# Two projections of the last edge pass in one dense stage, and the second layer's product added onto its own row and bias

## The chip, the cores and the metric

The kernel runs on one core of a Trainium2 chip. The time is that of one execution on the device in microseconds, the median over the runs. The engines are TensorE (PE, with its weight loads as PEld), VectorE (DVE), ScalarE (ACT), GpSimd (POOL) and SyncE (SP, which here only issues DMA transfers). They run apart from each other and meet at semaphores.

## The reference, cut to what matters

Four graph layers over 6250 nodes of 128 features and 106250 edges, each of the form `x = x + layer(relu(layernorm(x)))`. The change touches the end of the second layer and the start of the fourth.

```python
# second layer, its end
h_neigh = segment_sum(weighted, dst)
sum_h = h_self + h_neigh
prod_h = h_self * h_neigh
return leaky_relu(sum_h + prod_h @ W2_w + W2_b, SLOPE)

# fourth layer
z = concatenate([x[dst], x[src], edge_attr])
gate = sigmoid(z @ W_f + b_f)
core = softplus(z @ W_s + b_s)
agg = segment_sum(gate * core, dst)
return x + agg          # here x is the normed h
```

The fourth layer's product over z is split: each node is projected once for its role as source (`weights["ts"]`, 128 to 256) and once as destination (`weights["td"]`, with the bias), and the edge's own part is projected in the edge pass.

## The kernel before

Nodes lie in on-chip memory as 52 blocks of 128 (`NB`), node in the partition and 128 features along it; 49 (`BLKS`) hold real nodes and three are padding. So a whole state is 128 x 6656 numbers, its live part 128 x 6272. `x_v` is the running state, `h_v` the normed one.

The program is a list of stages. Each is a block with a program for each engine, and a barrier ends it: no engine begins the next stage before all have ended this one, and a stage with stores also waits until they have landed. Inside a stage engines wait for semaphores alone, and each engine runs its instructions in the order in which they are written.

`dense` multiplies every block by a matrix. It takes 26 batches (`DBATCHES`) of two blocks (`DB`). In a batch ScalarE copies the two blocks into a staging buffer, TensorE transposes them into PSUM, ScalarE copies them back out, TensorE multiplies, and VectorE takes the product out of PSUM, adding the bias where there is one.
Around the change these stages follow each other. `f1` (`finish1`, a `by_node` stage) scales the neighbours' sum `message`, clears `prod` and sets its live part to `h * message`. `d1b` is the dense stage with `prod` in and `prod_w` out. `f1b` has four operations of VectorE. In a `by_node` stage each of VectorE's operations waits for the one before. `norm` follows.

The last layer begins with `norm`, then `d3s` (the source projection, stored as table `tab3`), `d3d` (the destination projection with its bias into `own_both`, no store), `f3` (`x = x + h`), `sort_edges` (which only reads a flag and jumps here, since the edges come in order) and `gated`, the pass over the edges. There GpSimd gathers rows of `tab3` (L1344) for 220 batches of four tiles of edges, TensorE projects, ScalarE computes the two functions and VectorE adds them into `sums`, which VectorE clears at the stage's start (L2170). VectorE's L2218 adds the gathered rows to the projections and so waits for the gathers.

Of the kernel before, what the change touches and what calls it, by code (L numbers as in the profile page):

```python
# [139 lines left out]
def gnn(nc, io, out):  # L140
    with ExitStack() as ctx:
# [8 lines left out]
        def sem(name):  # L150
            in_use.append(nc.alloc_semaphore(name=name))
            return in_use[-1]
# [15 lines left out]
        def blocks(slab, width=D, n=NB):  # L168
            return slab[:, 0:n * width].rearrange("p (b f) -> p b f", f=width)
# [1003 lines left out]

        def dense(tag, sources, mats, bias, width, target=None, target2=None, table=None, relu=False,
                  own_column=None, pool_program=None, when=None):

            staged, turned, copied = sem(f"{tag}_staged"), sem(f"{tag}_turned"), sem(f"{tag}_copied")
# [9 lines left out]
            with ExitStack() as local, nc.Block(no_gpsimd_drain=True) as block:  # L1189
# [52 lines left out]
                @block.vector  # L1242
                def _(dve):
                    def body(dve):
                        def step(q, r):
                            dve.wait_ge(produced, q + 1)
                            if target is None and past(q, 2):
# [2 lines left out]
                                      [(target[:, bass.ds(q * DB, DB), :], 0, width)] if target2 is None else  # L1250
                                      [(t[:, bass.ds(q * DB, DB), :], i * D, D) for i, t in enumerate((target, target2))])
                            for dst, at, w in halves:
                                if bias is None:
                                    last = dve.tensor_copy(dst, op[r][:, :, at:at + w])
                                else:
                                    last = dve.tensor_tensor(dst, op[r][:, :, at:at + w],
                                                             bias[:, at:at + w].unsqueeze(1).to_broadcast([P, DB, w]),
                                                             ALU.add)
# [14 lines left out]
                if table is not None:  # L1273
# [3 lines left out]
                    def _(sp):  # L1277
# [9 lines left out]

                        only(when, sp, body)

        def gathers(pool, tag, sources, freed, ring=RING):

# [806 lines left out]
        def gated(tag, table, edge_t, sorted_t, own_both, sums):  # L2099
# [29 lines left out]
            with ExitStack() as local, nc.Block(no_gpsimd_drain=True) as block:  # L2129
# [37 lines left out]

                @block.vector
                def _(dve):
                    dve.memset(sums, 0.0).then_inc(cleared, 1)  # L2170
                    dve.tensor_copy(lo_pairs, by_dst["lo"][:, :].unsqueeze(2).to_broadcast([P, TILES, 2])
                                    ).then_inc(cleared, 1)
                    dve.wait_ge(cleared, 2)
                    load = BlockWords(nc, dve, by_dst["words"], 5)

                    def numbers(s):
# [198 lines left out]
        def finish1(dve, link):  # L2375
# [6 lines left out]
            link(dve.reciprocal(node[:, 3, :], node[:, 3, :]))  # L2382
            link(dve.tensor_tensor(node[:, 3, :], node[:, 3, :], node[:, 2, :], ALU.mult))
            link(dve.tensor_tensor(message, message, spread_out(node[:, 3, :]), ALU.mult))
            link(dve.memset(prod, 0.0))
            link(dve.tensor_tensor(live(prod), live(h_v), message, ALU.mult))

        def overall_max(pool):
# [23 lines left out]

        chain_of_f1[0] = diff
        by_node("f1", finish1_wrapped, pool_program=overall_max, act_program=exp_scale)
        prod_w = blocks(slab_b)
        dense("d1b", [prod], [weights["l1w2"]], biases["l1w2"], D, target=prod_w)

        def finish1b(dve, link):
            link(dve.tensor_tensor(message, message, live(h_v), ALU.add))
            link(dve.tensor_tensor(message, message, live(prod_w), ALU.add))  # L2420
            link(dve.scalar_tensor_tensor(message, message, SLOPE, message, ALU.mult, ALU.max))
            link(dve.tensor_tensor(live(x_v), live(x_v), message, ALU.add))

        by_node("f1b", finish1b)

# [16 lines left out]

        norm("n3")
        dense("d3s", [h_v], [weights["ts"]], None, 2 * D, table=tab3)
        own_both = blocks(slab_ab, 2 * D)
        dense("d3d", [h_v], [weights["td"]], biases["td"], 2 * D, target=own_both)
        by_node("f3", lambda dve, link: link(dve.tensor_tensor(x_v, x_v, h_v, ALU.add)))
        sort_edges("se", io["edge"], sorted_edge_t)
        gated("g3", tab3, io["edge_t"], sorted_edge_t, own_both, sums2)  # L2450

# [49 lines left out]
```

## Time and profile before

| what | value |
|---|---|
| median of 3 runs | 5964.64 us (5964.01 to 5971.37) |
| the profiled execution's own time | 5964.3 us |
| its span in the profile | 5962.4 us |
| TensorE busy | 4503.8 us, 76% |
| VectorE busy | 3448.4 us, 58% |
| ScalarE busy | 2778.0 us, 47% |
| GpSimd busy | 2986.5 us, 50% |
| mean granted clock of TensorE | 0.932 |

The busy shares are means over stages which differ: the second layer's end lies at 3003 to 3084 us of the span, the last layer's dense stages at 4656 to 4743 us, and the pass over its edges from there to 5941 us. What a change in one of them is worth is read from the rows of that stretch.

### The profile page before, as it was taken

What the parts mean: (1) busy time and instruction counts of PE and PEld (TensorE: products, weight loads), DVE (VectorE), ACT (ScalarE), POOL (GpSimd) and SP (SyncE); (2) the same over time, 40 slices, a digit from 0 to 9 for tenths busy, and PEclk for the clock granted to TensorE, in tenths of its full rate; (3) what the DMA queues carried; (4) which work ended last, traced back from release to release, by engine and by line L of the source; (5) the groups of instructions that cost most, each with busy time, mean ns of one, the idle gap of its engine ahead of it and who ended that gap; (6) DMA issues with size and microseconds to landing.
All of it is one profiled execution on the core that took longest, in us unless ns stands there. A gap on an engine that the chain in (4) does not pass through costs nothing. (4 is left out here: it accounts for less than half of the span.)

```text
span 5962.4 us, 120969 instructions
## 1 busy us (share of the span) xinstructions
PE 4503.8 (76%) x30367; PEld 3532.9 (59%) x30529; DVE 3448.4 (58%) x12716; ACT 2778.0 (47%) x5787; POOL 2986.5 (50%) x3092
## 2 busy tenths in 40 slices
PE   0114777777754877777739999999998599999997
PEld 0014777777743877777725555444444477777776
DVE  8613555555566766666677777100000577787777
ACT  4012444444432544444426666100000388888887
POOL 1776777777735777777700000000000177777775
PEclk9977999999976999999969999999999799999998
DMA  1011222222232222222202333555555255555554
GB/s 37 14 31 37 55 54 54 54 54 54 54 27 57 55 54 54 54 54 54 54 2 112 143 137 149 196 191 205 193 190 176 68 147 148 147 149 148 147 148 129
DMA packets 313904, 579.20 MB, mean 97 GB/s; under 512 B 73023, under 2 KB 218384, under 8 KB 313520
## 3 DMA queue, kind: packets, MB, share of 16 engines
q1 hardware_dynamic: 203328, 333.09, 16.9%
q0 software_dynamic: 110192, 242.20, 16.8%
q14 instruction: 290, 2.38, 0.1%
q8 instruction: 94, 1.54, 0.1%
HBM read 473.50 MB, written 102.37 MB: 97 GB/s over the span
## 5 line engine op out<-in xcount | busy, mean ns | idle before, releaser
L1344 POOL DMA_INDIRECT rings<-tab,stage_idx x2720 | 2658.2, 977 | 848.5 <-issue 814.9
L1935 PE MATMUL bs_a<-rings,slab_ab 128*128 128x512 bf16 (+1 forms) x3728 | 1070.9, 370 | 18.0 <-DMA rings<-adjacency 11.9
L1649 ACT ACTIVATE slab_ab<-a_x 128x512 f32<-128x512 f32 x460 | 274.6, 597 | 1445.9 <-PE a_x L1617 1377.9
L1329 POOL COPY stage_idx<-dst_idx 128x40 int32 (+1 forms) x44 | 16.7, 380 | 1751.5 <-POOLq L2051 1735.6
L1556 DVE SCALAR_TENSOR_TENSOR slab_acc<-slab_acc,slab_ab,a_o 128x129 f32 x1840 | 638.6, 347 | 401.7 <-PE a_o L1635 317.9
L1615 PE MATMUL a_x<-quarter,rings 128*128 128x128 f32 x3680 | 855.7, 316 | 0.0
L1614 PE MATMUL a_x<-far_bf,slab_ab 128*128 128x128 bf16 x1840 | 416.2, 226 | 529.6 <-issue 296.0
L1617 PE MATMUL a_x<-own,quarter 128*128 x3680 | 751.3, 288 | 0.0
L1935 PE MATMUL bs_a<-rings,slab_h 128*128 128x512 bf16 (+1 forms) x1844 | 678.8, 370 | 7.4 <-DMA rings<-adjacency 6.3
L1615 PEld LDWEIGHTS a_x<-quarter,rings 128*128 128x128 f32 x3680 | 592.5, 203 | 25.5
L1617 PEld LDWEIGHTS a_x<-own,quarter 128*128 128x128 f32 x3680 | 594.6, 203 | 0.1
L1658 ACT ACTIVATE slab_ab<-slab_ab 128x128 f32<-128x128 f32 x1840 | 583.3, 390 | 10.3 <-DVE slab_ab L1590 8.7
L1935 PEld LDWEIGHTS bs_a<-rings,slab_ab 128*128 128x128 bf16 x3822 | 373.1, 99 | 351.8 <-issue 11.0
L1614 PEld LDWEIGHTS a_x<-far_bf,slab_ab 128*128 128x128 bf16 x1840 | 189.1, 103 | 599.0 <-issue 510.0
L2245 PE MATMUL g_z<-w_edge,rings 128*128 128x256 f32 x1760 | 540.8, 389 | 0.3 <-ACT slab_h L2275 0.3
L2247 PE MATMUL g_z<-slab_ab,slab_h 128*128 x1760 | 525.5, 380 | 0.0
L1635 PE MATMUL a_o<-rings,slab_ab 128*128 128x129 f32 x3680 | 492.6, 277 | 0.2 <-DVE slab_acc L1556 0.2
L1891 DVE TENSOR_TENSOR spare<-w_l,late 128x1024 bf16<-128x1024 bf16 x637 | 425.9, 690 | 108.0 <-PE bs_c L1951 95.5
L1994 ACT ACTIVATE rings<-bs_c 128x512 bf16<-128x512 f32 (+1 forms) x637 | 364.5, 573 | 205.4 <-PE bs_c L1951 187.5
L1635 PEld LDWEIGHTS a_o<-rings,slab_ab 128*128 128x128 f32 x3680 | 454.7, 194 | 0.4 <-issue 0.4
L1575 DVE CUSTOM_DVE_ANT_0 slab_ab<-a_x,slab_ab 128x128 f32<-128x128 f32 x1840 | 422.1, 285 | 14.6 <-ACT slab_ab L1649 14.6
L2218 DVE TENSOR_TENSOR slab_h<-g_z,rings 128x1024 f32<-128x1024 f32 x220 | 269.4, 1225 | 233.5 <-DMA rings<-tab,stage_idx 197.2
(419 smaller groups left out, 7463.6 us busy)
## 6 DMA issues: line engine op xcount, KB each, us to landing
rings<-adjacency SPq DMA_DIRECT2D x182, 896.0 KB
adjacency<-rings SPq DMA_DIRECT2D x91, 896.0 KB, 3.5
rings<-in_edge_t SPq DMA_DIRECT2D x880, 64.0 KB
rings<-tab,stage_idx POOLq DMA_INDIRECT x2720
tab<-rings SPq DMA_DIRECT2D x52, 131.0 KB
tab<-rings SPq DMA_DIRECT2D x26, 256.0 KB, 2.1
grouped<-slab_acc POOLq DMA_INDIRECT x245
out<-slab_x SPq DMA_DIRECT2D x1, 3072.0 KB
```

What stands on the lines that cost most here:

```text
L1344: pool.indirect_dma_start(out=place[:, slot, k, :], out_offset=None, in_=table, in_offset=bass.IndirectOffsetOnAxis(ap=stage_idx[:, half * ...
L1556: dve.scalar_tensor_tensor(acc, acc, decay[(rr - 4) % 5][:, k:k + 1], op[r][:, k, 0:D + 1], ALU.mult, ALU.add).then_inc(merged, 1)
L1575: last = dve.tensor_tensor_reduce(out=score[c][:, k, :], in0=xp[c][:, k, :], in1=score[c][:, k, :], scale=1.0, scalar=FLOOR, op0=ALU.add, ...
L1614: pe.matmul(xp[r][:, k, :], mask[r][:, k, :], far_bf[:], start=True, stop=False)
L1615: pe.matmul(xp[r][:, k, :], ring[:, rr, k, D + 1:D + 2].to_broadcast([P, P]), quarter[:], start=False, stop=False)
L1617: last = pe.matmul(xp[r][:, k, :], quarter[:], own[:, bass.ds(block_of[k], 1)].to_broadcast([P, P]), start=False, stop=True)
L1635: last = pe.matmul(op[c][:, k, 0:D + 1], prob_t[c][:, k, :], ring[:, (rr - 3) % ARING, k, 0:D + 1], start=True, stop=True)
L1658: act.activation(prob[c][:, k, :], score[c][:, k, :], ACT.Exp, bias=minus[c][:, k:k + 1], scale=1.0 - SLOPE)
L1891: dve.tensor_tensor(hot[t % 3], lanes, in_pairs(pair_numbers(g)[:, i, :]), ALU.is_equal).then_inc(hot_ready, 1)
L1935: last = pe.matmul(ap[q % 2][:, 0:w], part[:, i * P:(i + 1) * P], counts[:, 0:w], start=(i == 0 and k == 0), stop=(i == BLKS - 1 and k == 2))
L2245: pe.matmul(zp[c][:, k, :], ering[:, (r4 - 1) % RING, k, :], weights["edge"][:, :], start=True, stop=False)
L2247: last = pe.matmul(zp[c][:, k, :], hot_t[c][:, k, :], own_both[:, bass.ds(block_of[k], 1), :].rearrange("p b f -> p (b f)"), start=False, ...
```

## The change

`d3s`, `d3d` and `f3` become one stage, `both_ends`. Each batch is staged and transposed once and then multiplied by both matrices, into two pairs of PSUM buffers. ScalarE draws the source product into the ring from which SyncE stores it, VectorE adds the bias to the destination product, and beside it adds h to x, a batch at a time. VectorE's first instruction there is the clearing of `sums`, which leaves the start of `gated`.

In the second layer, `d1b` adds each product onto `mixed1`, which VectorE fills at the head of the stage with own row, neighbours' sum and bias (`add_own`). `f1b` keeps two operations of its four, and `f1` clears only the three padding blocks of `prod`.

```diff
...
+                        if first:
+                            first(dve)
+
...
-                                if bias is None:
+                                if onto is not None:
+                                    to = onto[:, bass.ds(q * DB, DB), :]
+                                    last = dve.tensor_tensor(to, op[r][:, :, at:at + w], to, ALU.add)
+                                elif bias is None:
...
+        def both_ends(tag, table, target, sums):
...
+                @block.scalar
+                def _(act):
+                    def step(s, r):
+                        if within(s, DBATCHES):
+                            if past(s, 2):
+                                act.wait_ge(turned, s - 1)
+                            act.activation(stage[r], h_v[:, bass.ds(s * DB, DB), :], ACT.Copy).then_inc(staged, 1)
+                        if past(s, 1) and within(s, DBATCHES + 1):
+                            q = s - 1
+                            act.wait_ge(turned, q + 1)
+                            if past(s, 3):
+                                act.wait_ge(produced, q - 1)
+                            act.activation(tsb[1 - r], tp[1 - r][:], ACT.Copy).then_inc(copied, 1)
+                        if past(s, 2):
+                            q = s - 2
+                            act.wait_ge(produced, q + 1)
+                            if past(s, 4):
+                                act.wait_ge(stored[r], (q - r) * 8)
+                            act.activation(oring[r], from_src[r][:], ACT.Copy).then_inc(drawn, 1)
...
+                @block.tensor
+                def _(pe):
+                    def step(s, r):
+                        if within(s, DBATCHES):
+                            pe.wait_ge(staged, s + 1)
+                            if past(s, 2):
+                                pe.wait_ge(copied, s - 1)
+                            for u in range(DB):
+                                last = pe.transpose(tp[r][:, u, :], stage[r][:, u, :], ident[:])
+                            last.then_inc(turned, 1)
+                        if past(s, 1):
+                            q = s - 1
+                            pe.wait_ge(copied, q + 1)
+                            if past(s, 3):
+                                pe.wait_ge(drawn, q - 1)
+                                pe.wait_ge(added, q - 1)
+                            for u in range(DB):
+                                pe.matmul(from_src[1 - r][:, u, :], tsb[1 - r][:, u, :], weights["ts"][:, :],
+                                          start=True, stop=True)
+                                last = pe.matmul(to_dst[1 - r][:, u, :], tsb[1 - r][:, u, :], weights["td"][:, :],
+                                                 start=True, stop=True)
+                            last.then_inc(produced, 1)
...
+                @block.vector
+                def _(dve):
+                    dve.memset(sums, 0.0)
+                    bias = biases["td"][:, :].unsqueeze(1).to_broadcast([P, DB, wide])
+
+                    def step(q, r):
+                        here = bass.ds(q * DB, DB)
+                        dve.tensor_tensor(x_v[:, here, :], x_v[:, here, :], h_v[:, here, :], ALU.add)
+                        dve.wait_ge(produced, q + 1)
+                        dve.tensor_tensor(target[:, here, :], to_dst[r][:], bias, ALU.add).then_inc(added, 1)
...
+                @block.sync
+                def _(sp):
+                    def step(q, r):
+                        sp.wait_ge(drawn, q + 1)
+                        sp.dma_start(trows[:, bass.ds(q * DB, DB), :], oring[r]).then_inc(stored[r], 16)
...
-                    dve.memset(sums, 0.0).then_inc(cleared, 1)
...
-            link(dve.memset(prod, 0.0))
+            link(dve.memset(prod[:, BLKS:, :], 0.0))
...
-        prod_w = blocks(slab_b)
-        dense("d1b", [prod], [weights["l1w2"]], biases["l1w2"], D, target=prod_w)
+        mixed1 = blocks(slab_b)
+        own_added = sem("own_added")
+
+        def add_own(dve):
+
+            dve.tensor_tensor(live(mixed1), message, live(h_v), ALU.add).then_inc(own_added, 1)
+            dve.memset(mixed1[:, BLKS:, :], 0.0).then_inc(own_added, 1)
+            dve.wait_ge(own_added, 2)
+            dve.tensor_tensor(mixed1, mixed1, biases["l1w2"][:, :].unsqueeze(1).to_broadcast([P, NB, D]), ALU.add
+                              ).then_inc(own_added, 1)
+            dve.wait_ge(own_added, 3)
+
+        dense("d1b", [prod], [weights["l1w2"]], None, D, target=mixed1, first=add_own, onto=mixed1)
...
-            link(dve.tensor_tensor(message, message, live(h_v), ALU.add))
-            link(dve.tensor_tensor(message, message, live(prod_w), ALU.add))
-            link(dve.scalar_tensor_tensor(message, message, SLOPE, message, ALU.mult, ALU.max))
-            link(dve.tensor_tensor(live(x_v), live(x_v), message, ALU.add))
+            link(dve.scalar_tensor_tensor(live(mixed1), live(mixed1), SLOPE, live(mixed1), ALU.mult, ALU.max))
+            link(dve.tensor_tensor(live(x_v), live(x_v), live(mixed1), ALU.add))
...
-        dense("d3s", [h_v], [weights["ts"]], None, 2 * D, table=tab3)
-        own_both = blocks(slab_ab, 2 * D)
-        dense("d3d", [h_v], [weights["td"]], biases["td"], 2 * D, target=own_both)
-        by_node("f3", lambda dve, link: link(dve.tensor_tensor(x_v, x_v, h_v, ALU.add)))
+        own_both = blocks(slab_ab, 2 * D)
+        both_ends("d3", tab3, own_both, sums2)
```

On VectorE in the program of before, from the end of `f1` through `d1b` to `f1b`; names are destination<-sources, and `slab_acc` holds `message`, `slab_ab` holds `prod` and `prod_w`:

```order
L2384 TENSOR_TENSOR slab_acc<-slab_acc,node 128x49x128
L2385 MEMSET slab_ab 128x6656
L2386 TENSOR_TENSOR slab_ab<-slab_h,slab_acc 128x6272
L2301 UNCONDITIONAL_BRANCH
L1242 UNCONDITIONAL_BRANCH
L1256 TENSOR_TENSOR slab_ab<-d1b_op,b_l1w 128x256 x2
...
L2419 TENSOR_TENSOR slab_acc<-slab_acc,slab_h 128x49x128
L2420 TENSOR_TENSOR slab_acc<-slab_acc,slab_ab 128x49x128
L2421 SCALAR_TENSOR_TENSOR slab_acc<-slab_acc 128x49x128
L2422 TENSOR_TENSOR slab_x<-slab_x,slab_acc 128x6272
```

And the same place in the changed program, where `slab_ab` also holds `mixed1`:

```order
L2475 TENSOR_TENSOR slab_acc<-slab_acc,node 128x49x128
L2476 MEMSET slab_ab 128x384
L2477 TENSOR_TENSOR slab_ab<-slab_h,slab_acc 128x6272
L2392 UNCONDITIONAL_BRANCH
L1242 UNCONDITIONAL_BRANCH
L2511 TENSOR_TENSOR slab_ab<-slab_acc,slab_h 128x6272
L2512 MEMSET slab_ab 128x384
L2514 TENSOR_TENSOR slab_ab<-slab_ab,b_l1w 128x6656
L1258 TENSOR_TENSOR slab_ab<-d1b_op,slab_ab 128x256 x2
...
L2521 SCALAR_TENSOR_TENSOR slab_ab<-slab_ab 128x6272
L2522 TENSOR_TENSOR slab_x<-slab_x,slab_ab 128x6272
```

One large operation has gone from behind the loop over batches to ahead of it, one with the bias is new there, and one is gone.

On ScalarE in the program of before, the head and the loop of `d3s` (those of `d3d` read alike):

```order
L1202 ACTIVATE rings<-slab_h 128x256 x2
L1209 ACTIVATE rings<-d3s_tp 128x256
L100 UNCONDITIONAL_BRANCH
L100 ISA
L1202 ISA
L1202 ACTIVATE rings<-slab_h 128x256
L1208 REGISTER_ALU
L1209 ACTIVATE rings<-d3s_tp 128x256
L1202 ISA
L1202 ACTIVATE rings<-slab_h 128x256
L1209 ACTIVATE rings<-d3s_tp 128x256
```

And in the loop of the one stage that replaces both (`d_t` are the transposes, `d_s` the source product):

```order
L1319 ISA
L1319 ACTIVATE rings<-slab_h 128x256
L1324 REGISTER_ALU
L1325 ACTIVATE rings<-d_t 128x256
L1330 REGISTER_ALU
L1331 ACTIVATE rings<-d_s 128x512
L1319 ISA
L1319 ACTIVATE rings<-slab_h 128x256
L1325 ACTIVATE rings<-d_t 128x256
L1331 ACTIVATE rings<-d_s 128x512
```

The copy of the product for the store, 512 wide, stood on VectorE in `d3s` (L1254) and now stands behind the two other copies of each batch on ScalarE.

## Rows read from the trace of the kernel before

**Rows 1.** The windows view, core 0: stretch, length, busy by engine, clock, DMA share, GB/s
```profile
4656.00:4662.00 6.00, 5.23 (x16) 3.92 (x17) 0.69 (x1) 2.79 (x8) 0.00 (x0) 0.52 0.06 20
4662.00:4700.00 38.00, 29.19 (x143) 22.20 (x140) 17.29 (x25) 16.33 (x44) 0.00 (x0) 0.99 0.50 169
...
4709.00:4735.00 26.00, 26.00 (x141) 21.86 (x139) 16.23 (x24) 16.34 (x44) 0.00 (x0) 0.99 0.00 0
```

**Rows 2.** The groups of instructions of d3s, 4656 to 4700 us
```profile
L1254 DVE COPY rings<-d3s_op 128x512 f32<-128x512 f32 x26 | 18.0, 692 | 26.2 <-DMA tab<-rings 16.8 <-PE d3s_op L1234 8.8
L1202 ACT ACTIVATE rings<-slab_h 128x256 f32 (+1 forms) x26 | 10.6, 412 | 8.7 <-PEq L1140 8.3
...
L1209 ACT ACTIVATE rings<-d3s_tp 128x256 f32<-128x256 f32 x26 | 10.0, 383 | 19.7 <-PE d3s_tp L1225 19.7
```

**Rows 3.** The timeline of d3s: start, length, engine, line, what, idle before
```profile
4657.88 2.07 PE L1234 MATMUL d3s_op<-w_ts,rings 128*128 128x256 f32 x4
...
4699.20 0.69 DVE L1254 COPY rings<-d3s_op 128x512 f32<-128x512 f32 x1 [1.63 <-DMA tab<-rings]
4702.74 0.74 ACT L1202 ACTIVATE rings<-slab_h 128x256 f32<-128x256 f32 x2 [7.28 <-PEq L1189]
```

**Rows 4.** The source view of L1282, the stores: ns min/median/max, then landing
```profile
L1282 SPq DMA_DIRECT2D tab<-rings x78: 372/372/492, 322.4 to 4700.1; - x78
...
DMA to landing us min/median/max: 2.1/2.1/2.2
```

**Rows 5.** The timeline of d3d and f3
```profile
4711.36 1.03 PE L1234 MATMUL d3d_op<-w_td,rings 128*128 128x256 f32 x4
...
4715.69 1.03 PE L1234 MATMUL d3d_op<-w_td,rings 128*128 128x256 f32 x4
...
4733.04 2.04 PE L1234 MATMUL d3d_op<-w_td,rings 128*128 128x256 f32 x8
...
4735.24 0.69 DVE L1256 TENSOR_TENSOR slab_ab<-d3d_op,b_td 128x512 f32 x1 [0.32 <-PE d3d_op L1234]
4736.33 7.09 DVE L2448 TENSOR_TENSOR slab_x<-slab_x,slab_h 128x6656 f32<-128x6656 f32 x1 [0.39 <-PEq L1189]
```

**Rows 6.** The timeline at the start of the gated stage
```profile
4746.18 7.93 POOL L1344 DMA_INDIRECT rings<-tab,stage_idx  x1 [0.88 <-POOL stage_idx L1329]
4746.53 5.61 DVE L2170 MEMSET slab_acc<- 128x6656 f32 x1 [3.11 <-issue]
4752.05 1.01 DVE L2171 CAST late<-dst_lo 128x1760 bf16<-128x1760 f32 x1
4753.10 0.76 DVE L2207 TENSOR_TENSOR slab_h<-lane_bf,late 128x512 bf16<-128x512 bf16 x2
...
4754.41 0.95 POOL L1344 DMA_INDIRECT rings<-tab,stage_idx  x1 [0.30 <-issue]
...
4755.23 0.59 ACT L2275 ACTIVATE slab_h<-g_t 128x512 f32<-128x512 f32 x1
```

**Rows 7.** The waits of the gated stage, 4800 to 5930 us: total, times, longest
```profile
DVE slab_h L2218 <- DMA rings<-tab,stage_idx: 182.1, 180, 1.7
```

**Rows 8.** The windows view of the gated stage, instructions on `rings` alone
```profile
4753.00:5936.00 1183.00, 540.75 (x1760) 318.62 (x1760) 269.44 (x220) 0.00 (x0) 896.22 (x880) 0.99 0.53 146
```

**Rows 9.** The timeline of f1
```profile
3019.48 5.61 DVE L2385 MEMSET slab_ab<- 128x6656 f32 x1 [1.45 <-issue]
```

**Rows 10.** The timeline of d1b and f1b
```profile
3035.28 0.42 DVE L1256 TENSOR_TENSOR slab_ab<-d1b_op,b_l1w 128x256 f32<-128x256 f32 x1 [3.46 <-PE d1b_op L1234]
...
3037.69 0.42 DVE L1256 TENSOR_TENSOR slab_ab<-d1b_op,b_l1w 128x256 f32 x1 [0.70 <-PE d1b_op L1234]
...
3055.41 0.42 DVE L1256 TENSOR_TENSOR slab_ab<-d1b_op,b_l1w 128x256 f32 x1 [0.33 <-PE d1b_op L1234]
3056.22 6.69 DVE L2419 TENSOR_TENSOR slab_acc<-slab_acc,slab_h 128x6272 f32<-128x6272 f32 x1 [0.39 <-PEq L1189]
3062.95 6.69 DVE L2420 TENSOR_TENSOR slab_acc<-slab_acc,slab_ab 128x6272 f32<-128x6272 f32 x1
```

More of the change, by code:

```diff
@@ L1175, in dense @@
         def dense(tag, sources, mats, bias, width, target=None, target2=None, table=None, relu=False,
-                  own_column=None, pool_program=None, when=None):
+                  own_column=None, pool_program=None, when=None, first=None, onto=None):
             staged, turned, copied = sem(f"{tag}_staged"), sem(f"{tag}_turned"), sem(f"{tag}_copied")
@@ L1288, in _ @@
                         only(when, sp, body)
+        def both_ends(tag, table, target, sums):
+            staged, turned, copied = sem(f"{tag}_staged"), sem(f"{tag}_turned"), sem(f"{tag}_copied")
+            produced, drawn, added = sem(f"{tag}_produced"), sem(f"{tag}_drawn"), sem(f"{tag}_added")
+            stored = [sem(f"{tag}_stored{r}") for r in range(2)]
+            wide = 2 * D
+            pair = lambda at, w: [rows[:, at + r * 512:at + r * 512 + DB * w].rearrange("p (u f) -> p u f", u=DB)
+                                  for r in range(2)]
+            stage, tsb, oring = pair(0, D), pair(1024, P), pair(2048, wide)
+            trows = table.rearrange("(b p) f -> p b f", p=P)
+            with ExitStack() as local, nc.Block(no_gpsimd_drain=True) as block:
+                bank = lambda name, width: [local.enter_context(nc.psum_tensor(f"{tag}_{name}{r}", [P, DB, width], F32))
+                                            for r in range(2)]
+                tp, from_src, to_dst = bank("t", P), bank("s", wide), bank("d", wide)
+                @block.scalar
[17 more added lines that the diff above has]
+                            act.activation(oring[r], from_src[r][:], ACT.Copy).then_inc(drawn, 1)
+                    steps(act, DBATCHES, 2, 2, step)
+                @block.tensor
[20 more added lines that the diff above has]
+                            last.then_inc(produced, 1)
+                    steps(pe, DBATCHES, 2, 1, step)
+                @block.vector
[7 more added lines that the diff above has]
+                        dve.tensor_tensor(target[:, here, :], to_dst[r][:], bias, ALU.add).then_inc(added, 1)
+                    steps(dve, DBATCHES, 2, 0, step)
+                @block.sync
[3 more added lines that the diff above has]
+                        sp.dma_start(trows[:, bass.ds(q * DB, DB), :], oring[r]).then_inc(stored[r], 16)
+                    steps(sp, DBATCHES, 2, 0, step)
+                    for r in range(2):
+                        sp.wait_ge(stored[r], 16 * (DBATCHES // 2))
@@ L2169, in _ @@
                 def _(dve):
-                    dve.memset(sums, 0.0).then_inc(cleared, 1)
                     dve.tensor_copy(lo_pairs, by_dst["lo"][:, :].unsqueeze(2).to_broadcast([P, TILES, 2])
                                     ).then_inc(cleared, 1)
-                    dve.wait_ge(cleared, 2)
+                    dve.wait_ge(cleared, 1)
                     load = BlockWords(nc, dve, by_dst["words"], 5)
```

## Prediction

> **What bounds the kernel now.** I read the page first, then the timeline of the two places that the diff touches, then the views that say what each place waits for. One core runs a long chain of stages with barriers between them, so the span is the sum of the stages, and a stage counts by its own slowest engine. The profiled execution took 5964.3 us and its span is 5962.4 us, so 1.9 us lie around the span; the median of the three runs shown is 5964.64 us, 0.3 us above the profiled one. Sums below start from 5964.3.
>
> Place A is the stage d3s, d3d and the addition f3. In d3s TensorE is not the bound: VectorE's copies wait 16.8 us for the stores of the table [rows 2]. At the higher clock 25 copies fall in 38.00 us, 1.52 a batch [rows 1]. In d3d nothing is stored: four batches take 4715.69 - 4711.36 = 4.33 us, 1.083 each [rows 5], with TensorE busy for 26.00 of 26.00 us at a clock of 0.99 [rows 1], so TensorE's passes are the bound. Then VectorE alone adds h to x for 7.09 us [rows 5], and the next stage starts with 5.61 us of memset by VectorE with TensorE idle [rows 6].
>
> Place B is f1, d1b and f1b. VectorE's elementwise operations in f1 and f1b are chained, each waits for the last, and no other engine has work. d1b between them takes 0.770 us a batch ((3055.41 - 3037.69) / 23 [rows 10]), with VectorE busy 0.42 of it.
>
> **The change, place A.** Per batch the fused stage has TensorE do two transposes and, in the trace's counting, eight 128x256 passes where d3d has two and four. Four passes last (1.083 - 2 x 0.11) / 4 = 0.216 each; the 0.11 for a transpose pass is my estimate, half of the 128x256 pass because it is half as wide. So a batch costs 8 x 0.216 + 2 x 0.11 = 1.945 us, against 1.52 + 1.083 = 2.60 in the two stages. Twenty-six batches, without the two first pairs of transposes, are 50.6 - 0.4 = 50.1 us.
>
> The others must fit below 1.945 us. ScalarE: stage copy 0.41 and transposed copy 0.38 [rows 2], and now the draw of the 512 wide product from PSUM, for which the nearest row is 0.59 [rows 6]: 1.38. VectorE: 0.69 for the product with the bias [rows 5], and 0.42 for 256 columns of x + h, priced by d1b's addition of the same size [rows 10]: 1.11. Stores: a ring slot is drawn (0.59), issued (0.37 [rows 4]) and landed (2.1 [rows 4]), 3.1 us, and comes round every 3.89. So TensorE paces, and the store wait that held d3s is covered; if that cover failed by 0.1 us a round, it would cost 13 x 0.1 = 1.3 us.
>
> Order matters as well as sums. ScalarE's draw of batch s-2 waits for TensorE and stands ahead of the staging of s+1. TensorE needs that staging only after it has run batch s-1, so it has 1.9 us for a draw and a copy of about 1.0. No stall. The memset of the sums moves to the head of VectorE's work in this stage: it ends about 5.6 us in, near 4661.9, the first product is added by 4663.0, and TensorE wants that buffer back only for its third batch, after two batches at low clock, near 4663. Cost nothing; at worst 1 us.
>
> Start as before, at 4657.88 with the first 128x256 passes [rows 3]. The granted clock is 0.52 up to 4662 [rows 1], the 1.2 GHz level, so about 4.1 us deliver half and 2.1 are lost. TensorE ends at 4657.88 + 50.1 + 2.1 = 4710.1. The draw starts 0.16 later (as the last d3d addition does, 4735.08 to 4735.24 [rows 5]) and ends at 4710.9. Behind the last copy of d3s, whose store also must land, the next stage's first instruction came 4702.74 - 4699.89 = 2.85 later [rows 3]; behind a stage without a store it is 0.39 [rows 5]. The end that compares with f3's end at 4743.42 is therefore 4710.9 + 2.85 - 0.39 = 4713.4. VectorE's first instruction of the gated stage came 3.11 after f3 [rows 6]; that is now the cast, at 4716.5, where it was 4752.05. **Place A saves 35.6 us.**
>
> Whether the shift reaches the end depends on what paces the gated stage. VectorE's sum waits 182.1 us in 180 waits for the gathered rows [rows 7], so GpSimd's gathers do, at 1183 / 220 = 5.38 us a batch [rows 8]. Its first gather is recorded with 7.93 us, to 4754.11, 0.25 after VectorE's memset, cast and two comparisons have ended, while the next takes 0.95 [rows 6]. Without the memset the same tail of cast and comparisons follows, so the gathers start the same 35.6 us earlier. If they slip in before the cast, 2 us more are gained.
>
> **Place B.** f1: the 6656 column memset, 5.61 [rows 9], shrinks to 384 columns. In proportion to the columns that is 0.32; no shorter memset is shown, and a fixed part can add some tenths. Nothing hides either: -5.29.
>
> d1b: three operations now stand ahead of VectorE's loop. The product of f1 ends at 3025.09 + 0.03 + 6.69 = 3031.8, the block opens 0.4 later, and then come 6.69 (as in f1b [rows 10]), 0.32, and 7.09 for 6656 columns [rows 5]: 3046.4. TensorE and ScalarE have meanwhile filled both PSUM buffers and wait. 
>
> f1b: two of four operations go, at 3062.95 - 3056.22 = 6.73 each [rows 10]: -13.46.
>
> Place B: -5.29 + 11.5 - 13.46 = -7.2.
>
> **Sum.** 5964.3 - 35.6 - 7.2 = 5921.5, predicted as 5922. The likeliest case's own range adds the bounds above (-2.1 for no loss to the clock and -2 for the gather; +2 for a longer low clock, +1 for the memset, +1.4 in d1b) and the spread of the runs shown, up to 7 us: 5915 to 5933.
>
> **Rivals.**
> *ScalarE's draw becomes part of the path.* If the wait for the product ahead of the draw serialises with TensorE, each batch costs 1.945 + 0.59 and the stage 26 x 0.59 = 15.3 us more: 5937. For it: one in-order queue holds all three copies, and ScalarE is at 1.38 of 1.945. Against it: the order argument above. 7 in 100.
>
> *The gathers' pace shifts.* A batch takes 5.38 us where VectorE's and GpSimd's operations interleave, and a new phase could move that by 0.1 either way, 22 us over 220 batches: 5900 or 5944. Against it: the waits of up to 1.7 us for gathers [rows 7] absorb phase. 7 in 100.
>
> *Slower: TensorE runs the fused stage at the low clock.* A batch would be 3.9 us, the stage 50 us longer less the 2.1 already counted: 5922 + 48 = 5970. It decides from 42.8 us of loss on, 22 of 26 batches at 1.2 GHz. Against it: d3d, fully busy, was granted 0.99, and d3s too, though busy for only 29.19 of 38.00 us [rows 1]. 3 in 100.
> The Trainium skill, page "TensorE: Matmul & The Clock Gate", section "A second HAM failure mode: psum-queue depth-cycling", says that a kernel that cycles through PSUM banks each iteration can idle briefly between groups of matmuls so often that the clock swings between its two levels. The fused stage alternates four product buffers, so by that rule it would lose up to the 48 us just worked out, where by the trace's rows it loses 2.1. The trace disagrees with the rule for this pattern: d3s alternates two buffers with idle gaps and kept 0.99.
>
> *It doesn't do what it says.* That the fused stage saves less because d3s was bound by stores which still have to pass: a store-bound batch took 1.52 us, so the stores would have to slow by 0.4 us each. Under 1 in 100, counted with the first rival.
>
> **Numbers.** Forecast 83 in 100. The first two rivals fill the upper side to 5944 and the lower to 5900; the range 5912 to 5940 leaves out under 2 in 10. The change is far outside 0.2% (12 us), which is about what a measurement of this kernel can tell from no change: faster 0.95, same 0.02, slower 0.03.
>
> **What would show it.** In the profile after: 26 periods of 1.94 to 1.95 us in the fused stage, TensorE without waits for `drawn`, `added` or stores, clock near 1 from the third batch on; the cast near 4709 (4716.5 less 7.2, 4709.3); the first gather shorter than 7.93 us; in d1b some 10 us of idle TensorE, then 0.77 a batch; two operations in f1b; the gated stage still 5.38 a batch. A period of 2.5 in the fused stage, a clock of 0.5 there, or a gated batch off 5.38 by 0.05 or more would make the prediction wrong.

## The result, and the profile after

The changed kernel takes 5918.58 us (median of 4 runs, 5917.25 to 5920.74) against 5966.10 us for the kernel before on the same occasion (4 runs, 5964.01 to 5971.37). The ratio is 0.9919, 95% interval 0.9902 to 0.9937: 0.8% faster, and the interval is clear of no change. The prediction was 5922 us, with 5912 to 5940 as its range. The profiled execution took 5918.14 us, its span is 5915.5.

The two profiles can be compared stage by stage, since the program has barriers there. The second layer's end runs from the scaling of `message` to the next norm's first reduction, the last layer's dense part from ScalarE's first copy to the cast in the gated stage, and the gated stage from the cast to the last addition of h and the sums, the last operation of VectorE.

| stretch, us | before | after | difference | predicted |
|---|---|---|---|---|
| start to the scaling of `message` | 3011.34 | 3012.15 | +0.81 | 0 |
| second layer's end | 73.44 | 65.30 | -8.14 | -7.2 |
| third layer, untouched | 1571.47 | 1570.03 | -1.44 | 0 |
| dense part of the last layer | 95.80 | 59.19 | -36.61 | -35.6 |
| gated stage | 1188.93 | 1187.47 | -1.46 | 0 |
| sum | 5940.98 | 5894.14 | -46.84 | -42.8 |

VectorE's timeline of the changed kernel, second layer's end (start, length, line, what, idle before):

```profile
3018.99 0.38 DVE L2476 MEMSET slab_ab<- 128x384 f32 x1
...
3026.70 6.69 DVE L2511 TENSOR_TENSOR slab_ab<-slab_acc,slab_h 128x6272 f32<-128x6272 f32 x1 [0.61 <-PEq L2392]
...
3033.84 7.09 DVE L2514 TENSOR_TENSOR slab_ab<-slab_ab,b_l1w 128x6656 f32<-128x6656 f32 x1
3040.96 0.76 DVE L1258 TENSOR_TENSOR slab_ab<-d1b_op,slab_ab 128x256 f32<-128x256 f32 x2
3042.91 0.42 DVE L1258 TENSOR_TENSOR slab_ab<-d1b_op,slab_ab 128x256 f32 x1 [1.20 <-PE d1b_op L1234]
3044.19 0.42 DVE L1258 TENSOR_TENSOR slab_ab<-d1b_op,slab_ab 128x256 f32 x1 [0.85 <-PE d1b_op L1234]
...
3061.83 0.42 DVE L1258 TENSOR_TENSOR slab_ab<-d1b_op,slab_ab 128x256 f32 x1 [0.33 <-PE d1b_op L1234]
3062.66 6.69 DVE L2521 SCALAR_TENSOR_TENSOR slab_ab<-slab_ab 128x6272 f32<-128x6272 f32 x1 [0.40 <-PEq L1189]
...
3077.45 7.09 DVE L1152 TENSOR_REDUCE stats<-slab_x 128x52 f32<-128x6656 f32 x1 [1.37 <-PEq L158]
```

These answer to [rows 9] and [rows 10]. The short clearing is 0.38 us. The three operations ahead of the loop run back to back, and the first two sums follow them at once. The third sum comes 1.95 us after the first, the next ones 1.28, 1.26 and 0.98 us apart, and later 0.77 a batch as before. The last sum is at 3061.83, and two operations are left behind it.

The windows view of the changed kernel (stretch, length, busy by engine with counts, granted clock, DMA share, GB/s):

```profile
4647.90:4653.00 5.10, 5.01 (x14) 3.76 (x15) 4.08 (x1) 1.26 (x4) 0.00 (x0) 0.50 0.00 0
4653.00:4700.00 47.00, 46.86 (x240) 40.55 (x239) 26.31 (x50) 27.93 (x71) 0.00 (x0) 0.99 0.38 129
...
3041.50:3046.00 4.50, 4.47 (x22) 4.50 (x23) 1.49 (x4) 1.74 (x5) 0.00 (x0) 0.52 0.00 0
3046.00:3062.00 16.00, 15.59 (x121) 13.58 (x119) 8.67 (x21) 13.09 (x38) 0.00 (x0) 1.00 0.00 0
```

TensorE's clock is near 0.5, the 1.2 GHz level, up to about 4653 in the fused stage, and again in d1b between 3041.5 and 3046, after TensorE had waited 10 us for its buffers. In the fused stage's steady part TensorE is busy for 46.86 of 47.00 us at 0.99, where [rows 1] has 29.19 of 38.00 for d3s.

The timeline of the changed kernel at the head of the fused stage, and in its middle:

```profile
4647.95 1.11 PE L1343 MATMUL d_t<-ident,rings 128*128 128x128 f32 x4 [53.42 <-ACT rings L1319]
...
4648.92 5.61 DVE L1362 MEMSET slab_acc<- 128x6656 f32 x1 [1.99 <-issue]
...
4653.11 0.79 PE L1352 MATMUL d_s<-w_ts,rings 128*128 128x256 f32 x2
...
4654.44 0.36 DVE L1367 TENSOR_TENSOR slab_x<-slab_x,slab_h 128x256 f32<-128x256 f32 x1
4654.72 0.68 DVE L1369 TENSOR_TENSOR slab_ab<-d_d,b_td 128x512 f32<-128x512 f32 x1
...
4655.03 0.38 PE L1343 MATMUL d_t<-ident,rings 128*128 128x128 f32 x2
...
4655.55 0.67 PE L1352 MATMUL d_s<-w_ts,rings 128*128 128x256 f32 x2
```

```profile
4672.93 0.38 PE L1343 MATMUL d_t<-ident,rings 128*128 128x128 f32 x2
...
4676.82 0.38 PE L1343 MATMUL d_t<-ident,rings 128*128 128x128 f32 x2
```

The two rows are two batches apart, so from one pair of transposes to the next it is (4676.82 - 4672.93) / 2 = 1.945 us, the predicted figure to the last digit. The clearing of the sums starts at 4648.92, about 1.4 us later than the stage opens. Behind it stand the first addition of h to x and then the first sum, which ends at 4655.40 and gives the product buffer back. The third batch's products follow at 4655.55, which is 0.52 us behind the start of the transposes ahead of them (4655.03), where it is 0.22 in the steady part: a wait of 0.3 us for VectorE.

The timeline of the changed kernel from the last draw on:

```profile
4702.12 0.60 ACT L1331 ACTIVATE rings<-d_s 128x512 f32<-128x512 f32 x1 [1.13 <-PE d_d L1354]
...
4706.63 1.28 ACT L2358 ACT_TABLE_LOAD   x1 [3.91 <-PEq L2143]
...
4706.67 1.12 DVE L2262 CAST late<-dst_lo 128x1760 bf16<-128x1760 f32 x1 [3.75 <-PEq L2143]
...
4707.74 1.19 POOL L1436 DMA_INDIRECT rings<-tab,stage_idx  x1 [0.88 <-POOL stage_idx L1421]
...
4711.45 1.19 PE L2336 MATMUL g_z<-w_edge,rings 128*128 128x256 f32 x2 [2.10 <-DMA rings<-in_edge_t]
...
4716.90 1.23 DVE L2309 TENSOR_TENSOR slab_h<-g_z,rings 128x1024 f32<-128x1024 f32 x1 [6.37 <-PE g_z L2338]
```

These rows answer to [rows 6]. The cast starts 0.04 us after ScalarE's first instruction instead of 6.98 us behind it, and the first gather is recorded with 1.19 us, not 7.93. But the first sum with gathered rows comes 10.23 us after the cast, where it was 8.33 (4760.38 to 4752.05 in the trace before): TensorE now waits for the first columns of edges, 4711.45, and makes its first products at the low clock. The gated stage is 1187.47 us nevertheless: from the first of these sums to the last it takes 1163.83 us where it took 1167.20, 5.314 us a batch against 5.330.

### The profile page after: what moved, and what is told of

Its sections match the earlier page's. It is cut to its first block and busy times, and to the rows that moved or that the text cites. A ratio compares the mean times of both kernels' runs of the same rounds, so it can differ in the third digit from the quotient of the medians.

```text
span 5915.5 us, 120628 instructions
## 1 busy us (share of the span) xinstructions
PE 4499.4 (76%) x30315; PEld 3539.3 (60%) x30477; DVE 3426.0 (58%) x12716; ACT 2770.8 (47%) x5761; POOL 2977.9 (50%) x3092
```

## The experiments

**One part at a time.** e1 is the fused stage with the second layer's end as before; e2 is the reverse. Their edits are the two halves of the diff.

> The fused stage alone; the second layer's end is as before. My theory (the two parts add, each by its own stage): from the first ScalarE copy of the dense stage to the cast of the gated stage 59.2 us as in the changed kernel (95.8 before), and with 1.5 us less in the gated stage the whole kernel 38 us below before, near 5928. Rival (the parts share a gain, such as code or clock state that carries over from the second layer): a sum of the two single gains that differs from the joint one by more than 3 us.

> The second layer's change alone, with the last layer's dense stages as before. My theory: from the scaling of the message to the next norm 65.3 us (73.4 before), so 8.1 us less, of which 6.5 in f1, 13.8 in f1b and 12.2 given back in d1b; the whole 8 us below before, near 5958, which is inside what a run can tell. Rival (the changed stages would not gain by themselves, the 1.3 us beyond the clearing's own duration in f1 is chance of one profile): 6.8 us.

e1: 5931.49 us (4 runs), ratio to before 0.9938 (0.9921 to 0.9955). Its dense part takes 59.2 us, its second layer's end 74.1. e2: 5964.92 us (10 runs), ratio 0.9993 (0.9983 to 1.0002); second layer's end 65.3 us, dense part 94.8. So each part has its length with or without the other, and they add. The medians say the same: 39.1 and 5.7 us below the kernel before of their occasion, 44.8 in sum, against 47.5 for both together. In whole time e2 alone can't be told from no change, though its own stage is 8.1 us shorter: what its edit does not touch was 8.6 us longer in sum than in the profile before.

e1 showed something besides. Its timeline from the first transposes to the third batch:

```profile
4656.10 1.12 PE L1343 MATMUL d_t<-ident,rings 128*128 128x128 f32 x4 [55.20 <-ACT rings L1319]
...
4659.13 0.82 PE L1352 MATMUL d_s<-w_ts,rings 128*128 128x256 f32 x2
...
4662.87 0.68 DVE L1369 TENSOR_TENSOR slab_ab<-d_d,b_td 128x512 f32<-128x512 f32 x1
...
4663.70 0.67 PE L1352 MATMUL d_s<-w_ts,rings 128*128 128x256 f32 x2 [1.15 <-DVE slab_ab L1369]
```

Here TensorE's passes shorten in the first batch already, 3.0 us after its first transposes (5.2 us in the changed kernel), and it then waited 1.15 us for VectorE's first sum, which stood behind the clearing. The third batch starts 4663.70 - 4656.10 = 7.60 us after the stage's first transposes; in the changed kernel it is 4655.55 - 4647.95 = 7.60 too. That the two agree, with the clock rising at different times, points to the clearing and what VectorE does right behind it as what sets it.

**h joins x in a stage of its own again.**

```diff
-                        dve.tensor_tensor(x_v[:, here, :], x_v[:, here, :], h_v[:, here, :], ALU.add)
...
         both_ends("d3", tab3, own_both, sums2)
+        by_node("f3", lambda dve, link: link(dve.tensor_tensor(x_v, x_v, h_v, ALU.add)))
```

> The changed kernel, but h is added to x in a stage of its own behind the fused one, as before. My theory (TensorE paces the fused stage, so the 26 small additions lie under it): the fused stage is as long as in the changed kernel, 1.945 us a batch, and the whole is 7.5 to 8 us slower than the changed kernel (7.09 and a block's opening of 0.4), near 5926. Rival (VectorE's two operations a batch hold TensorE up): the fused stage gets shorter and the loss is under 6 us.

5932.89 us (4 runs), ratio to before 0.9939 (0.9923 to 0.9956): 37.7 us below the kernel before of its occasion, where the changed kernel is 47.5 below. The timeline of e3:

```profile
4709.63 0.60 ACT L1331 ACTIVATE rings<-d_s 128x512 f32<-128x512 f32 x1 [1.13 <-PE d_d L1354]
...
4713.55 7.09 DVE L2546 TENSOR_TENSOR slab_x<-slab_x,slab_h 128x6656 f32<-128x6656 f32 x1 [3.10 <-PEq L1308]
4722.28 1.28 ACT L2357 ACT_TABLE_LOAD   x1 [12.05 <-PEq L2142]
...
4722.32 1.12 DVE L2261 CAST late<-dst_lo 128x1760 bf16<-128x1760 f32 x1 [1.69 <-PEq L2142]
```

The dense part is 67.0 us, 7.8 more than 59.2, and the fused stage itself is 0.3 us shorter (last draw 54.3 us after the first copy, 54.6 in the changed kernel). So 25 of the 26 additions beside the products are hidden, as the first theory has it. The one that is not stands between the clearing and the first sum: without its 0.36 us the third batch's products start 7.27 us after the first transposes, where they start 7.60 in the changed kernel.

**The clearing back in the gated stage.**

```diff
-                    dve.memset(sums, 0.0)
...
+                    dve.memset(sums, 0.0).then_inc(cleared, 1)
                     dve.tensor_copy(lo_pairs, by_dst["lo"][:, :].unsqueeze(2).to_broadcast([P, TILES, 2])
                                     ).then_inc(cleared, 1)
-                    dve.wait_ge(cleared, 1)
+                    dve.wait_ge(cleared, 2)
```

> The changed kernel, but the sums are cleared at the start of the gated stage again. Theory 1 (the long clearing brings a start delay of its own, seen as 3.1 us of issue ahead of it in the gated stage before against none ahead of the cast now): the cast comes 5.6 + 1.5 to 2 = 7.1 to 7.6 us later after the fused stage's last draw, the first gather is recorded with over 7 us again, and the whole is 5.5 to 7 us slower than the changed kernel. Theory 2 (the delay is the fetching of code behind the preceding stage and not the clearing's): 5.6 us later and no more.

5928.64 us (4 runs), ratio 0.9936 (0.9919 to 0.9952): 42.0 us below the kernel before of its occasion. The timeline of e4 at the gated stage:

```profile
4709.55 1.28 ACT L2358 ACT_TABLE_LOAD   x1 [3.90 <-PEq L2142]
...
4710.66 7.93 POOL L1435 DMA_INDIRECT rings<-tab,stage_idx  x1 [0.88 <-POOL stage_idx L1420]
4711.01 5.61 DVE L2261 MEMSET slab_acc<- 128x6656 f32 x1 [5.16 <-issue]
4716.53 1.01 DVE L2262 CAST late<-dst_lo 128x1760 bf16<-128x1760 f32 x1
```

From ScalarE's first instruction to the cast it is 4716.53 - 4709.55 = 6.98 us, where the changed kernel has 0.04: 6.94 more. That is a little under theory 1's 7.1 to 7.6 and well over theory 2's 5.6. The first gather is back at 7.93. Yet the dense part is only 5.6 us longer (64.8 against 59.2), because the fused stage is 1.3 us shorter. Both theories' numbers appear in it; the parts tell them apart. The 1.3 us are not the clearing's alone: in this profile TensorE's passes shortened 3.0 us after its first transposes, as in e1, and e10 below, without VectorE's clearing but with a later clock, gains 0.65.

**Fewer products.** TensorE leaves out the destination product of each batch's second block, and VectorE reads the first block's instead.

```diff
-                                last = pe.matmul(to_dst[1 - r][:, u, :], tsb[1 - r][:, u, :], weights["td"][:, :],
...
+                                if u == 0:
+                                    pe.matmul(to_dst[1 - r][:, :, :].rearrange("p u f -> p (u f)")[:, 0:256], tsb[1 - r][:, u, :], weights["td"][:, :],
+                                              start=True, stop=True)
```

> The changed kernel, but TensorE leaves out the destination product of the second block of each batch (VectorE reads the first block's in its place), so two of its eight passes go and the output is not the reference's. Theory 1 (TensorE alone paces the fused stage): a batch falls from 1.945 by 2 x 0.216 to 1.51 us, or to 1.55 where the ring of stores takes over (3.1 us for each two batches); ScalarE's 1.38 stays under it. Theory 2 (the draw, behind TensorE in ScalarE's queue, is part of the path): a batch stays above 1.8 us. One look; the whole would be 10 to 11 us below the changed kernel.

One run, 5914.38 us. TensorE's transposes in e5, a batch apart each:

```profile
4671.47 0.38 PE L1343 MATMUL d_t<-ident,rings 128*128 128x128 f32 x2
...
4672.99 0.38 PE L1343 MATMUL d_t<-ident,rings 128*128 128x128 f32 x2
...
4674.50 0.38 PE L1343 MATMUL d_t<-ident,rings 128*128 128x128 f32 x2
```

(4674.50 - 4671.47) / 2 = 1.515 us a batch: TensorE's passes and nothing else. Six 128x256 passes of 0.216 us and two transposes of 0.11 are 1.516. The draw is not part of the path, and the ring of stores, which I had at 1.55 us a batch, does not hold even this. The dense part is 49.15 us, 10.0 less.

**Clearings of five sizes** in f1, each waiting for the one before.

```diff
+            link(dve.memset(prod, 0.0))
+            link(dve.memset(prod, 0.0))
+            link(dve.memset(prod[:, 0:26, :], 0.0))
+            link(dve.memset(prod[:, 0:13, :], 0.0))
+            link(dve.memset(prod[:, 0:6, :], 0.0))
             link(dve.memset(prod[:, BLKS:, :], 0.0))
```

> The changed kernel with five more clearings of prod in f1, each waiting for the one before: 6656 columns twice, then 3328, 1664, 768, and 384 as before. Theory 1 (a long clearing brings a start delay, as 1.45 us in f1 before and none ahead of the 384 columns now): 1.3 to 1.5 us ahead of both 6656 ones, and less or none ahead of the short ones, so a size can be told from which it comes. Theory 2 (it is code that has to be fetched at this place): 1.5 us ahead of the first alone.

One run, 5936.81 us. VectorE's timeline in e6:

```profile
3011.32 6.69 DVE L2475 TENSOR_TENSOR slab_acc<-slab_acc,node 128x6272 f32<-128x6272 f32 x1
3019.46 5.61 DVE L2476 MEMSET slab_ab<- 128x6656 f32 x1 [1.45 <-issue]
3026.52 5.61 DVE L2477 MEMSET slab_ab<- 128x6656 f32 x1 [1.45 <-issue]
3032.88 2.83 DVE L2478 MEMSET slab_ab<- 128x3328 f32 x1 [0.76 <-DVE slab_ab L2477]
3036.13 1.45 DVE L2479 MEMSET slab_ab<- 128x1664 f32 x1 [0.41 <-DVE slab_ab L2478]
3037.80 0.70 DVE L2480 MEMSET slab_ab<- 128x768 f32 x1 [0.23 <-DVE slab_ab L2479]
3038.64 0.38 DVE L2481 MEMSET slab_ab<- 128x384 f32 x1
```

The gap ahead grows with the size: 1.45, 1.45, 0.76, 0.41, 0.23 us, and about 0.1 before the 384 columns. The second 6656 has it as well as the first, so theory 2 falls. The gap is in proportion, 1.45 / 6656 = 0.22 ns a column, so the reading "a delay before long clearings" falls too: gap and recorded length together are 7.06 us for 6656 columns and 2.83 + 0.76 = 3.59 for 3328, which is 1.06 and 1.08 ns a column, like the 7.09 us of an addition of 6656 columns [rows 5]. So a clearing costs VectorE that long, and its record shows only four fifths of it. Whether the engine works during the gap or waits in proportion to the size, the rows do not tell.

**The own row beside the products** in d1b, in place of ahead of the loop.

```diff
+        def own_beside(dve, q):
+            here = bass.ds(q * DB, DB)
+            dve.tensor_tensor(mixed_src[:, here, :], mixed_src[:, here, :], h_v[:, here, :], ALU.add)
...
+        dense("d1b", [prod], [weights["l1w2"]], biases["l1w2"], D, target=prod_w, each=own_beside)
...
+            link(dve.tensor_tensor(message, message, live(prod_w), ALU.add))
```

`own_beside` stands ahead of the wait for the product, and `mixed_src` is `message` with its three padding blocks, which f1 clears.

> The changed kernel, but in the second layer the own row is added onto the neighbours' sum beside the products, a batch at a time ahead of the wait for the product; the product and the bias go to prod_w as before, and three operations are left in f1b. My theory (VectorE idles 0.35 us of each 0.77 us batch in d1b, and a large operation ahead of the loop leaves that idle; one of 256 columns fits into it): d1b is 24.4 to 26.2 us (36.6 in the changed kernel), f1b 21.5 (14.8), one more short clearing 0.4, so the second layer's end takes 60.3 to 62.1 us instead of 65.3 and the whole is 3 to 5 us below the changed kernel. Rival (two small operations a batch make VectorE the bound, 0.85 us and over): no gain or a loss.

5917.30 us (4 runs), ratio 0.9910 (0.9895 to 0.9925). VectorE's timeline in e7, head and end of d1b:

```profile
3022.05 6.69 DVE L2480 TENSOR_TENSOR slab_ab<-slab_h,slab_acc 128x6272 f32<-128x6272 f32 x1
3029.35 0.43 DVE L2514 TENSOR_TENSOR slab_acc<-slab_acc,slab_h 128x256 f32<-128x256 f32 x1 [0.61 <-PEq L2394]
...
3053.59 6.69 DVE L2520 TENSOR_TENSOR slab_acc<-slab_acc,slab_ab 128x6272 f32<-128x6272 f32 x1 [0.53 <-PEq L1189]
```

From the product's end in f1 (3028.74) to f1b it is 24.85 us, against 24.41 before and 36.57 in the changed kernel: the second operation costs 0.4 us over 26 batches. The second layer's end takes 60.8 us instead of 65.3. The whole time can't show that: the ratio's interval overlaps the changed kernel's.

**The clearing on GpSimd**, with e7's edit (e8 and e11, the same kernel) and alone (e10).

```diff
+                @block.gpsimd
+                def _(pool):
+                    pool.memset(sums, 0.0)
...
-                    dve.memset(sums, 0.0)
```

> e7 and, in the fused stage, the clearing of the sums on GpSimd, which is idle there, in place of VectorE's head. My theory (VectorE's clearing starts about 1.5 us late and ends after TensorE wants its third batch's buffers, which costs 0.3 to 1.3 us): the fused stage 1.3 us shorter than in the changed kernel, as it was without any clearing there (57.9 from its first copy to the cast, against 59.2), and the whole 4 to 6 us below the changed kernel, near 5913. Rival (GpSimd's clearing and VectorE's additions block each other's memory ports): the first additions stretch from 0.4 to several us and nothing is gained.

> The changed kernel unaltered, for the runs beside it on the same chip. Expected: the same stage lengths as in its first profile within 0.3 us (65.3 us for the second layer's end, 59.2 us for the fused stage up to the cast), and 46 us below before within 3 us. If the stages that the change doesn't touch move by some us against its first profile, their differences between kernels are no effect of an edit.

> The changed kernel with the sums cleared by GpSimd in the fused stage instead of by VectorE, and nothing else. Theory (VectorE's clearing at the head of the stage holds the third batch): 57.8 us from the first copy to the cast, 1.3 us under the changed kernel. Rival (the 1.3 us seen with both edits come from the second layer's edit, which leaves the last layer in another clock phase): 59.2 us.

> The own rows beside the products and the clearing on GpSimd again, now beside the changed kernel on the same chip. By the stage lengths (60.2 against 65.3 and 57.8 against 59.2 us) it should be 6.5 us below the changed kernel; the untouched stages, which differed by up to 10 us in sum between kernels, can hide that, so anything from 0 to 10 us below would agree.

e8: 5919.84 us (5 runs), ratio 0.9912 (0.9898 to 0.9926). Side by side later: the changed kernel 5921.83 us (e9, 5 runs, 0.9922, 0.9908 to 0.9935), e10 5922.65 (5 runs, 0.9924, 0.9910 to 0.9937), e11 5916.59 (5 runs, 0.9915, 0.9902 to 0.9929). The whole times don't separate these three, nor e8 from the changed kernel. By stages, second layer's end and dense part are 65.1 and 59.2 in e9, 65.4 and 58.5 in e10, 60.2 and 57.85 in e8, 60.8 and 59.3 in e11. The timelines of e8 and of e11 at the second and third batch:

```profile
4649.54 5.64 POOL L1339 MEMSET slab_acc<- 128x6656 f32 x1 [1634.42 <-POOLq L1140]
...
4650.02 1.11 PE L1349 MATMUL d_t<-ident,rings 128*128 128x128 f32 x4 [53.29 <-ACT rings L1321]
...
4653.05 0.87 PE L1358 MATMUL d_s<-w_ts,rings 128*128 128x256 f32 x2
...
4656.35 0.60 PE L1358 MATMUL d_s<-w_ts,rings 128*128 128x256 f32 x2
```

```profile
4639.90 1.11 PE L1349 MATMUL d_t<-ident,rings 128*128 128x128 f32 x4 [55.38 <-ACT rings L1321]
...
4645.91 0.83 PE L1360 MATMUL d_d<-w_td,rings 128*128 128x256 f32 x2
...
4647.66 0.60 PE L1358 MATMUL d_s<-w_ts,rings 128*128 128x256 f32 x2
```

In e8 GpSimd clears in 5.64 us; the two additions of h to x that VectorE starts meanwhile take 0.43 and 0.41 us, which is their length in the changed kernel too. The third batch's products start 4656.35 - 4650.02 = 6.33 us after the first transposes; the passes shorten in the first batch (0.87). In e11 it is 4647.66 - 4639.90 = 7.76 us: the passes of the first batch and the first of the second are still 1.06 long and shorten only at 4645.91 (0.83). In e10 it is 7.02 us, with the clock rising between the two, and its 58.5 us fit neither the 57.8 of its theory nor the 59.2 of its rival. So without VectorE's clearing the head lasts as long as the low clock makes it; with it, it is 7.60 us in the profiles of the changed kernel, of e9 and of e1, whenever the clock rose. The clearing on VectorE costs 0 to 1.3 us, by when the clock rises, and the theory that expected 1.3 in every run was wrong.

## Why the prediction was right

**Place A, the fused stage** (-35.6 predicted, -36.6 measured). The term that carries it, 1.945 us a batch bounded by TensorE, is what the trace shows, and e5 shows that it is TensorE and by how far: with two passes fewer the batch follows them to 1.515. The rival of the draw on the path falls with it, and so does the one on the clock: it was 0.99 in the steady part though the stage alternates four product buffers. That answers the rule that I had cited from the Trainium skill, page "TensorE: Matmul & The Clock Gate", section "A second HAM failure mode: psum-queue depth-cycling": the clock did not swing here. The short idle times between groups of matmuls that the rule speaks of hardly occur in the fused stage, where TensorE was busy for 46.86 of 47.00 us, so it is d3s, with gaps and 0.99, that disagrees with the rule [rows 1].

Two terms were off, in opposite directions. One is the stage itself: from first copy to the end of the last draw it is 55.24 us against 54.65 in the sum, +0.6. The low clock was nearly as I had it: the first two batches with the transposes between and behind them took 5.9 us where 3.7 is their length at the higher clock, a loss of 2.2 against 2.1. The memset was not free: it costs VectorE 7.06 us and not 5.61, ends 7 us into the stage, and the third batch waited 0.3 us behind it here and 1.15 in e1, so "Cost nothing; at worst 1 us" was wrong. The sign that TensorE would not wait for `added` failed at this one place. The other term is the start of the gated stage. I had put VectorE's first instruction 3.11 us after the preceding stage, a row whose instruction was a memset; 1.4 of it belonged to the memset, and the cast came 3.95 us after the last draw against 5.57 in the sum, -1.6. e3 gives the same opening without a store before it: the cast 1.69 us behind f3's addition, not 3.11.

**Place B, f1** (-5.29 predicted, -6.5 measured: 13.78 to 7.25 us from the scaling's start to the product's). The same mis-sized term again: the clearing that went was 7.06 us long with its hidden part and the one left 0.5. e6 shows it.

**Place B, d1b** (+11.5 predicted, +12.2 measured). The mechanism was right, three operations ahead and a restart at the low clock. I was 0.7 short ahead of the clock's term: the loop's first sum came 14.87 us after the end of f1's product and not 14.6, and the third sum 1.95 us behind it, where I had 1.5. The batches after it lost 1.2 us to the low clock, where I had 1.3.

**Place B, f1b** (-13.46 predicted, -13.8 measured). Right, with 0.3 more at the opening of the norm: the idle time ahead of its first reduction is 1.37 us where it was 1.69 (3084.78 in the trace before).

**The gathers.** The shift did reach the end. The gated stage was 1188.93 us before and 1187.47 after; in the other kernels it was 1186.1 to 1191.5. The rival of a new pace did not come true: 5.314 us a batch against 5.330, which is 3.4 us over the stage and within what the other kernels spread over. The gathers did not slip in before the cast either. Their start was not all that the first sum waited for: with the gathers earlier, the edge columns and TensorE's start at the low clock are next, and took 1.9 us of the lead back at that sum. The sum of the prediction had no term for that, and none for the 3.4 us of pace that made up for it; this part is luck.

**What is left open.** 2.1 us of the 46.8 lie in stretches whose code the edits leave alone, but for the clearing that left the gated stage. Over the profiles of all kernels run here those stretches differ by 14 us in sum (5767 to 5781), and e8 and e11, the same kernel, by nearly 12. So the agreement within 4 us of 5922 owes something to chance. That of the two places, within 1 us each, rests on the right mechanisms, but in each of them errors of both signs partly cancel (+0.6 and -1.6; -1.2, +0.7 and -0.3). The cast came at 4706.67 where the prediction had 4709.3, by these and by the untouched stretches. What moves the untouched stretches was not tried.

## What to carry to other kernels

Two stages that stream the same input and wait for different things (here one for its stores, one for TensorE) can be worth fusing: the fused one costs the largest sum on one engine, here TensorE's 1.945 us a batch against 1.52 and 1.083 apart, and the waits for stores disappear under it. Before work is moved ahead of a loop, look at what the engine idles inside the loop: in d1b the own row fits there for 0.4 us. With the bias ahead of the loop it costs 12.2 us, and the one operation more that it saves in f1b is 6.7. So the better form of the second edit is e7's, 4.5 us shorter by its stage. When a stage's effect is a few microseconds in 6000, compare lengths between barriers; the profiled spans of one and the same kernel, e8 and e11, were 5918.4 and 5908.7.

## What the runs showed of the hardware that I had not expected

A clearing on VectorE takes the time of an addition over as many columns, 7.06 us for 6656, and the profile's record shows 5.61 of it, with the rest as "issue" ahead. Gap and length have to be added when such a row is priced: 1.45 us here in f1, and 1.42 of the 3.11 ahead of the gated stage's clearing [rows 6] by the 1.69 that e3's cast shows. The Trainium skill, page "VectorE: DVE Perf Modes", section "Zero memsets can be issued as uint32 (trn2)", says that a memset takes one cycle per element whatever the type; gap and record together come to an addition's pace, 1.06 ns a column, the record alone to 0.84. If an addition takes a cycle for each column, which no run here shows by itself, the trace agrees with the page by the two together and not by the record alone.

The first gather is recorded with 7.93 us in every profile that has VectorE's clearing beside it (the kernel before, e2 and e4), and with 1.19 us without. So the clearing delays it. But in both cases the record ends about 0.3 us after VectorE's cast and first two comparisons (4754.11 behind 4753.86 before, 4708.93 behind 4708.59 after), so these may hold it as well; no run here separates them. The two additions of h to x on VectorE beside GpSimd's own clearing (e8) showed no such wait.

The low clock at the head of the fused stage ended at different times in stages of the same work: TensorE's passes shorten 3.0 us after its first transposes in e8 and 6.0 us after them in e11, the same kernel. That is 1.4 of the 1.5 us by which their dense parts differ.
